# Expert tiles that gather, finish and scatter their own rows, and routing inside the projection's block

### Which function is being tuned?

```python
# x: [2, 2048, 256] f32; 16 heads of 16; relative positions clipped at 128; 8 experts, 256 -> 1024 -> 256
xn = layernorm(x)
scores = (q @ k.T + q . rel_k[clip(j - i)]) / sqrt(16)
w = softmax(scores)
s = (w @ v + w . rel_v[clip(j - i)]) @ Wo.T + bo
expert = argmax(xn @ Wg + bg)                       # one expert for each token
y = gelu_tanh(xn @ W1[expert]) @ W2[expert]
out = x + s * silu(y)
```

### What was edited?

- The routing arithmetic moves into the block of `project`, behind the last logits on the same engines; the barrier between the two is gone, and so are the zero fill of `x_sorted`, the table itself, and `y_sorted`.
- In `attend`, step `hb == 1`, SyncE copies x into the first half of a new DRAM table `x_s` (32 copies of 128 KB, DRAM to DRAM) and GpSimd scatters 32 tiles of token numbers (8 bytes each token) into a table `slots`, filled beforehand with spare numbers. The scatter of xn rows in the last step is gone.
- In `experts`, the projected attention rows go to the second half of `x_s` (8 writes of 512 KB from GpSimd's queue). Each expert tile gathers its rows of xn and later of `x_s`, three buffers deep, computes silu(y) as 0.5 * y * (1 + tanh(y / 2)), multiplies by s, adds x and scatters the result to the output. `finish` is gone. The loops are unrolled, and TensorE waits for the second weights before the first output instead of before the second hidden layer.

```diff
+                link = chain(dve, link_sem)          # project, DVE, behind the last products()
+                dve.wait_ge(vg_evac, TILES)
...
-                sp.wait_ge(zero_set, 1)
-                sp.dma_start(dram["xs"].rearrange("(t p) d -> p t d", p=P), zeros[:, :].unsqueeze(1).to_broadcast([P, XT, D])).then_inc(zeros_out, 16)
...
+                    if hb == 1 and off < TILES:      # attend, SyncE
+                        sp.dma_start(dram["x_s"][off * P:(off + 1) * P, 0, :], x_tok[off * P:(off + 1) * P, :]).then_inc(x_copied, 16)
+                    if hb == 2 and off == 2:
+                        sp.wait_ge(slots_filled, 16 * TILES)
+                        sp.dma_start(slots[:, :, :], dram["slots"].rearrange("(t p) k -> p t k", p=P)).then_inc(slots_in, 16)
...
-                    if at_end(hb) and 0 <= tok < TILES:
-                        k, slot = divmod(tok, GROUP)
-                        pool.wait_ge(row_in[k % 2], 16 * (k // 2 + 1))
-                        pool.indirect_dma_start(out=dram["xs"][:, :], out_offset=bass.IndirectOffsetOnAxis(ap=pos_i[:, tok:tok + 1], axis=0),
-                                                in_=rows[k % 2][:, slot, :], in_offset=None).then_inc(sorted_out[k % 2], 16)
+                    if hb == 1 and off < TILES:
+                        if off == 0:
+                            pool.wait_ge(slots_set, 16)
+                        pool.indirect_dma_start(out=dram["slots"][:, :], out_offset=bass.IndirectOffsetOnAxis(ap=pos_i[:, off:off + 1], axis=0),
+                                                in_=tok_i[:, off, :], in_offset=None).then_inc(slots_filled, 16)
...
+            @block.gpsimd                            # experts
+            def _(pool):
+                def fetch_x(T):
+                    if T < XT:
+                        wait(pool, x_tp, T - RING + 1)
+                        pool.indirect_dma_start(out=xs[T % RING][:, :], out_offset=None, in_=dram["xn"][:, :],
+                                                in_offset=rows_of(dram["xn"], T, 1)).then_inc(xs_in[T % RING], 16)
+                def fetch_x_s(T):
+                    if T < XT:
+                        wait(pool, out_done[T % RING], landed(T) - 16)
+                        pool.indirect_dma_start(out=xg[T % RING][:, :, :].rearrange("p k d -> p (k d)"), out_offset=None,
+                                                in_=dram["x_s"].rearrange("t k d -> t (k d)"),
+                                                in_offset=rows_of(dram["x_s"], T, 1)).then_inc(xg_in[T % RING], 16)
+                def put(T):
+                    pool.wait_ge(res_ready, T + 1)
+                    pool.indirect_dma_start(out=out[:, :], out_offset=rows_of(out, T, 0), in_=xg[T % RING][:, 0, :],
+                                            in_offset=None).then_inc(out_done[T % RING], 16)
+                for T in range(RING):
+                    fetch_x(T)
+                s_tab = dram["x_s"].rearrange("(t p) k d -> p t k d", p=P)
+                for g in range(TILES // SG):
+                    pool.wait_ge(s_ready, SG * (g + 1))
+                    pool.dma_start(s_tab[:, SG * g:SG * (g + 1), 1, :], s_rows[g % 2][:, :, :]).then_inc(s_out[g % 2], 16)
+                for i in range(2):
+                    pool.wait_ge(s_out[i], 16 * (TILES // SG // 2))
+                for T in range(RING - 1):
+                    fetch_x_s(T)
+                for T in range(XT):
+                    fetch_x(T + RING)
+                    fetch_x_s(T + RING - 1)
+                    put(T)
...
+                for T in range(XT):                  # experts, TensorE
+                    e = pe.value_load(expert_i[0:1, T:T + 1], min_val=0, max_val=NE - 1)
                     for half in range(2):
+                        hidden(T, e, half)
+                        if T > 0:
+                            turn_hidden(T - 1, half)
+                    if T + 1 < XT:
+                        turn_x(T + 1)
+                    if T == 1:
+                        pe.wait_ge(w2_in, 16 * NE)
+                    if T > 0:
+                        output(T - 1, e_before)
...
+                def tanh(T):                         # experts, ScalarE
+                    act.wait_ge(y_mm, T + 1)
+                    wait(act, res_ready, T - 1)
+                    nc.scalar.activation(gate[T % 2][:, :], py[:, 0:D], ACT.Tanh, scale=0.5).then_inc(tanh_done, 1)
+                for T in range(XT):
+                    hidden(T)
+                    if T > 0:
+                        tanh(T - 1)
...
+                def finish(T):                       # experts, VectorE
+                    g, r = gate[T % 2], T % RING
+                    dve.wait_ge(tanh_done, T + 1)
+                    nc.vector.scalar_tensor_tensor(g[:, :], g[:, :], 1.0, py[:, 0:D], ALU.add, ALU.mult).then_inc(y_used, 1)
+                    dve.wait_ge(y_used, T + 1)
+                    dve.wait_ge(xg_in[r], landed(T))
+                    nc.vector.scalar_tensor_tensor(g[:, :], g[:, :], 0.5, xg[r][:, 1, :], ALU.mult, ALU.mult).then_inc(gated, 1)
+                    dve.wait_ge(gated, T + 1)
+                    nc.vector.tensor_tensor(xg[r][:, 0, :], g[:, :], xg[r][:, 0, :], ALU.add).then_inc(res_ready, 1)
...
+                for T in range(1, XT):
+                    turn_hidden(T - 1)
+                    turn_x(T + 1)
+                    finish(T - 1)
...
-        finish(nc, io, dram, attn, pos_i, out)
```

More of the change, by code:

```diff
@@ L23 @@
 XT = TILES + NE - 1
+RING = 3
+OUT_ROWS = (TILES + RING) * P
 EPS = 1e-5
@@ L126, in project @@
         pv = [ctx.enter_context(nc.psum_tensor(f"pv{i}", [P, 512], F32)) for i in range(2)]
+        iota_i = sb("iota_i", [P, XT], I32)
+        iota_f = sb("iota_f", [P, XT], F32)
+        iota_e = sb("iota_e", [P, NE], F32)
+        iota_c = sb("iota_c", [P, TILES], F32)
+        before = sb("before", [P, P], BF16)
+        ones = sb("ones", [P, P], BF16)
+        top = sb("top", [P, TILES], F32)
+        eq = sb("eq", [P, TILES, NE], F32)
+        pick = sb("pick", [P, TILES], F32)
+        oh = sb("oh", [P, TILES, NE], BF16)
+        tot = sb("tot", [P, TILES, NE], F32)
+        cum = [sb(f"cum{i}", [P, TILES, NE], F32) for i in range(2)]
+        base = sb("base", [P, TILES, NE], F32)
+        more = sb("more", [P, NE, TILES], F32)
+        nt = sb("nt", [P, NE], F32)
+        end = [sb(f"end{i}", [P, NE], F32) for i in range(2)]
+        first = sb("first", [P, NE], F32)
+        posf = sb("posf", [P, TILES], F32)
+        past = sb("past", [P, XT, NE], F32)
+        expf = sb("expf", [P, XT], F32)
+        pr = ctx.enter_context(nc.psum_tensor("pr", [P, 2, TILES * NE], F32))
+        iota_set = sem("iota_set")
+        tri_set = sem("tri_set")
+        link_sem = sem("route_link")
+        oh_ready = sem("oh_ready")
+        counts_mm = sem("counts_mm")
+        pos_ready = sem("pos_ready")
         x_first = sem("x_first")
@@ L222, in _ @@
                                        pattern=[[-1, P]], channel_multiplier=1).then_inc(ident_set, 1)
+                pool.iota(iota_i[:, :], pattern=[[1, XT]], base=0, channel_multiplier=0).then_inc(iota_set, 1)
+                pool.memset(ones[:, :], 1.0).then_inc(tri_set, 1)
+                pool.memset(before[:, :], 1.0).then_inc(tri_set, 1)
+                pool.wait_ge(tri_set, 2)
+                pool.affine_select(out=before[:, :], in_=before[:, :], compare_op=ALU.is_gt, fill=0.0, base=0,
+                                   pattern=[[1, P]], channel_multiplier=-1).then_inc(tri_set, 1)
                 v_pairs = dram["v"].rearrange("(h b) p i d -> b p h (i d)", b=B)
@@ L328, in _, with over @@
                 products(CHUNKS - 1, 1)
+                link = chain(dve, link_sem)
+                dve.wait_ge(vg_evac, TILES)
+                def over(ap, shape, axis):
+                    return ap.unsqueeze(axis).to_broadcast(shape)
+                TE = [P, TILES, NE]
+                dve.wait_ge(iota_set, 1)
+                link(v.tensor_copy(iota_f[:, :], iota_i[:, :]))
+                v.tensor_scalar(iota_e[:, :], iota_f[:, 0:NE], -float(NE), None, ALU.add)
+                v.tensor_scalar(iota_c[:, :], iota_f[:, 0:TILES], float(P), None, ALU.mult)
@@ new lines, in _ @@
+                link(v.tensor_reduce(top[:, :], lg_all[:, :, :], AX_X, ALU.max))
+                link(v.tensor_tensor(eq[:, :, :], lg_all[:, :, :], over(top[:, :], TE, 2), ALU.is_ge))
+                link(v.tensor_tensor(eq[:, :, :], eq[:, :, :], over(iota_e[:, :], TE, 1), ALU.mult))
+                link(v.tensor_reduce(pick[:, :], eq[:, :, :], AX_X, ALU.min))
+                v.tensor_tensor(oh[:, :, :], over(iota_e[:, :], TE, 1), over(pick[:, :], TE, 2), ALU.is_equal).then_inc(oh_ready, 1)
@@ new lines, in _ @@
+                dve.wait_ge(counts_mm, 1)
+                v.tensor_copy(cum[0][:, :, :], pr[:, 1, :].rearrange("p (t e) -> p t e", e=NE))
```

(246 more changed lines are left out.)

118 lines of the change are left out of this document (17 added, 101 removed).

### What does the profiler show before the change?

One profiled execution on the slowest core, in us unless ns is written; L12 is line 12 of the kernel. 1 busy time (PEld: TensorE's weight loads), 2 busy tenths in 40 slices (PEclk: granted clock), 3 DMA queues, 4 the chain that ended last, 5 costly groups with the idle time before them and its releaser, 6 DMA issues. The chain is left out here.

```text
span 2707.9 us, 48933 instructions
## 1 busy us (share of the span) xinstructions
PE 2427.3 (90%) x15216; PEld 1180.9 (44%) x15217; DVE 1817.5 (67%) x4947; ACT 1746.8 (65%) x3996; POOL 798.7 (29%) x1880
## 2 busy tenths in 40 slices
PE   6828999999999999999999999999999987999991
PEld 3402444444444444444444444444444444666661
DVE  6558777777777777777777777777777752322223
ACT  4514777777777777777777777777777774111111
POOL 1222333333333333333333333333333343000005
PEclk9956999999999999999999999999999998999996
DMA  6648777777777777777677767777777655300005
GB/s 215 194 147 269 227 220 235 237 219 229 239 233 229 233 240 233 220 235 239 217 225 233 235 217 235 238 229 231 236 240 228 213 177 211 123 31 31 31 29 190
DMA packets 364301, 548.10 MB, mean 202 GB/s; under 512 B 24640, under 2 KB 276528, under 8 KB 364080
## 3 DMA queue, kind: packets, MB, share of 16 engines
q1 hardware_dynamic: 356112, 526.45, 62.8%
q0 software_dynamic: 7968, 18.91, 2.3%
HBM read 270.73 MB, written 274.46 MB: 201 GB/s over the span
## 5 line engine op out<-in xcount | busy, mean ns | idle before, releaser
L1088 DVE TENSOR_REDUCE part<-ps 128x1 f32<-128x512 f32 (+3 forms) x2048 | 1188.4, 590 | 445.8 <-PE ps L972 433.7
L1150 ACT ACTIVATE probs_T<-pst 128x512 f32<-128x512 f32 (+3 forms) x2048 | 986.2, 525 | 395.0 <-PE pst L981 392.6
L972 PE MATMUL ps<-k_front,q_front 96*128 96x512 bf16 x2048 | 791.1, 393 | 12.4 <-DVE part L1086 2.1
L930 PE MATMUL pout<-probs_T,v_far 128*32 128x512 f32 (+3 forms) x4864 | 550.8, 533 | 40.8 <-ACT probs_T L1126 31.5
L843 POOL TENSOR_TENSOR left_T<-probs_T,left_mask 128x128 f32<-128x128 f32 x512 | 220.0, 430 | 987.3 <-ACT probs_T L1126 788.2
L972 PEld LDWEIGHTS ps<-k_front,q_front 96*128 96x128 bf16 x2048 | 198.9, 97 | 586.4 <-DVE part L1088 298.3
L981 PE MATMUL pst<-q_back,k_left 102*128 102x512 bf16 (+3 forms) x1024 | 350.0, 343 | 0.9 <-ACT probs_T L1150 0.6
L981 PE MATMUL pst<-q_back,k_right 102*128 102x512 bf16 (+3 forms) x1024 | 348.7, 342 | 0.4
L1163 ACT ACTIVATE band<-band,negm 128x384 f32<-128x384 f32 (+1 forms) x512 | 305.7, 597 | 0.1
L1086 DVE CUSTOM_DVE_ANT_0 band<-ps,band 128x256 f32<-128x256 f32 (+2 forms) x704 | 299.4, 425 | 0.0
L930 PEld LDWEIGHTS pout<-probs_T,v_far 128*32 128x32 f32 x4864 | 174.5, 108 | 238.3 <-issue 211.7
(11 more groups left out here) (156 smaller groups left out, 2191.0 us busy)
## 6 DMA issues: line engine op xcount, KB each, us to landing
rel_scores<-rel SPq DMA_DIRECT2D x128, 1024.0 KB, 7.9
band_probs<-band SPq DMA_DIRECT2D x128, 768.0 KB, 4.3
pwin<-band_probs SPq DMA_DIRECT2D x128, 512.0 KB, 5.8
band<-rel_scores SPq DMA_DIRECT2D x64, 768.0 KB, 6.6
band<-rel_scores SPq DMA_DIRECT2D x64, 576.0 KB, 5.4
w<-in_w_dram SPq DMA_DIRECT2D x16, 1024.0 KB, 12.7
band<-rel_scores SPq DMA_DIRECT2D x64, 128.0 KB, 6.0
q_terms<-terms SPq DMA_DIRECT2D x48, 128.0 KB
```

Source lines behind the costliest of these rows:

```text
L930: return nc.tensor.matmul(pout[32 * g:32 * g + 32, c0:c1], values, probs, start=first, stop=False, skip_group_check=True)
L972: nc.tensor.matmul(ps1[u % 2][:, :], q_front[a.par][:, a.s * P:(a.s + 1) * P], k_front[a.par][:, u * CW:(u + 1) * CW], start=True, stop=Tr ...
L1088: ins = nc.vector.tensor_reduce(peak, src, AX_X, ALU.max)
L1150: ins = nc.scalar.activation(probs_T[t.s % 2][:, u * CW + c0:u * CW + c1], pst[u % 2][:, c0:c1], ACT.Exp, scale=SCALE)
```

### How fast was the old version?

| what | value |
|---|---|
| profiled execution | 2709.98 us, its span 2707.9 us |
| PE busy in the span | 2427.3 us (90%) |
| `project`, PE busy in 0 to 40 / 40 to 80 / 80 to 120 us | 20.00 / 30.40 / 34.93 us |
| DMA share in 40 to 80 us | 0.79, 243 GB/s |
| one head step of `attend`, PE busy in 325 to 450 us | 118.76 of 125 us, DMA share 0.76 |
| last work of `attend` (DVE, L1103) | starts at 2266.73 us, takes 0.42 us |
| first load of `experts` (wo, L1230) | issued at 2272.58 us |
| DMA share in 2290 to 2300 and 2320 to 2330 us | 1.04 (394 GB/s) and 0.25 |
| last 58 us (2650 to 2708), PE busy | 1.24 us |

### Did it help?

Run time went down by 2.4%.

The changed kernel takes 2640.33 us (median, 2637.23 to 2645.5) against 2706.86 us: a ratio of 0.9758, 95% interval 0.9738 to 0.9778. About 66.5 us are gone. The profiled execution took 2641.73 us; its span, from its first instruction to its last, is 2640.0 us against 2707.9 us.

A forecast was written before the change was run, and what follows sets the result against it. The prediction took the expert tiles as bound by TensorE, with the stage behind them hanging on GpSimd's gathers. Its terms summed as 2708 - 49 - 11 - 5 + 3 + 2 = 2648 us, range 2634 to 2662 us.

The forecast's parts named there:

- the largest step: Behind the last expert tile: about 49 of some 57 us go, with an estimated 8 us left exposed for the last tile.
- The tiles hide the new work: Expert tiles: each tile's gathers, tanh, three VectorE operations and scatter fit beside the matmuls; only the last tile's stay exposed.
- The way to the other side: Each of 39 expert tiles waits 2 us for gathers, scatter or table switches: 78 us, time 2726 us; chance of slower 0.03.
- Routing came off the path: Between projection and attention: routing runs inside the projection's block while transfers drain, so about 11 us go.
- the term of 3 us for new traffic in one step of attention: One attention step: the 32 copies and the scatter of token numbers add traffic, costing 3 us.
- The step on the zero fill: Projection: without the 5 MB zero fill, 5 us of the transfer waits (7.3 us ScalarE, 6.8 us VectorE) go.
- The step on the start of the experts: Start of experts: 4 MB of projected rows compete with 16 MB of weights, costing 5 us, of which 3 come back.
- the earlier start: End of attention: nothing waits for the row scatter any more, which gives back 3 us.

### Why was the prediction right, and which of its steps were not?

The forecast was 2648 us and the kernel took 2640.33 us, 66.5 us less than before where 60 us less was forecast. Sign and size held, and so did the amount of the largest step. Two other terms missed, and one gain was not foreseen; they partly made up for each other, so that the number came out so near is in part luck.

**The main cause: a separate last stage is gone.** In the kernel before, a stage of gathers, silu, product, sum and store stood behind the last expert tile, 56.7 us from the last matmul to the end. Now each expert tile finishes its own rows beside the next tile's matmuls, and 7.4 us are left. The forecast said that 49 of 57 us go; the traces show 49.3 us. With the stage left out of the kernel before altogether, the time fell by 53.6 us to 2654.42 us, so the stage accounts for the greater part of the gain of 66.5 us. The reason given, that everything there hung on GpSimd issuing 32 gathers in a row, was only part of it: with plain loads in place of the gathers the kernel before got just 15.6 us shorter, and the transfers then kept the DMA engines full (a share of 1.09 at 351 to 356 GB/s). The overlap with the matmuls is worth far more here (49.3 us) than a faster fetch alone.

**The tiles hide the new work, as forecast.** In 150 us of expert tiles TensorE is busy for all of them, with VectorE at 56.71 us, ScalarE at 29.98 us and GpSimd at 55.14 us. The way to the other side that was named (tiles that wait for gathers, for scatters or for ScalarE's table switches, 2 us each) did not come about: in the two layers of the expert tiles TensorE waits 3.0 us in all for VectorE (1.8 and 1.2 us in two lines), and the trace after has a single table load on ScalarE in the whole stage, at 2315.53 us and ahead of the first gelu; 39 tanh among 78 gelu bring no other.

**Routing came off the path as forecast, and the gain was lost at once.** The forecast took 11 us; between the last logits and the first matmul of attention 13.9 us went. But the term of 3 us for new traffic in one step of attention (the copies of x and the scatter of token numbers) was mis-sized and named the wrong transfers: attention took 12.4 us longer. The cause is the fill of the slot table with spare numbers, 39 KB written by one transfer in 4992 pieces of 8 bytes. It landed 22.5 us after its issue, the 192 KB load of q rows (`q_front`) issued 2.7 us behind it on another queue took 19.8 us, TensorE waited 15.3 us for the q rows (2.8 us in the kernel before), and no engine worked from 188 to 200 us. With the table filled in 128 runs of 312 bytes the transfer landed in 1.9 us, the wait was 2.5 us, the last work of attention came 15.1 us earlier (2251.09 against 2266.19 us), and the kernel took 2629.57 us, 0.9708 of the kernel before against 0.9758. The 32 copies of x that the forecast had charged for cost nothing that shows: with them in place and the fill in long runs, attention took 2091.46 us against 2092.34 us before.

The Trainium skill, in "DMA: Bandwidth & Descriptors", "Rules for kernel authors", says that an access whose last dimension isn't contiguous becomes one descriptor (the order to a DMA engine for one piece) for each element, and should be rearranged. The fill here is a near case and not the same: its last dimension was contiguous, but only one slot's pair of numbers, 8 bytes, long. What the rule advises, to rearrange for longer contiguous runs, agrees with the runs: 22.5 us against 1.9 us for the same 39 KB.

**The step on the zero fill failed.** The forecast took 5 us for the zero fill of 5 MB that falls away. The last logits came at 142.92 us before and at 143.93 us after; over four traces with the fill they lie between 140.84 and 144.14 us, over two without it at 142.59 and 143.93 us. ScalarE's wait of 7.3 us for a transfer did vanish, and by the logits of the 20th of 32 tiles the changed kernel was 4.8 us ahead (96.64 against 101.45 us). But VectorE's wait for the store of normalised rows only moved: it was 6.8 us and ended at 74.41 us before, and was 3.9 us and ended at 100.73 us after, and by the 24th tile the lead was down to 0.4 us (115.03 against 115.42 us). All four traces with the fill have this wait between 72 and 75 us (3.3 to 6.8 us), both without it have it near 100 us (3.5 and 3.9 us). Why the store is late there stays open.

**The step on the start of the experts is not settled.** A net cost of 2 us was forecast; from the last work of attention to the first output matmul the time fell from 62.81 to 61.28 us, but in the run with the table filled in long runs it was 64.27 us. The writes of projected rows do hold up the work while the weights load: VectorE waited 9.0 us for them while projecting. Against that stands the earlier start, as forecast: the first of the 1 MB weight loads is issued 1.8 us behind the start of attention's last work, against 7.7 us before.

**What the forecast did not see: the unrolled loop.** It had no term for the unrolling and took the tiles, with TensorE busy for 143.41 of 150 us, as bound by TensorE, without a reason for the missing 6.6 us. These were the turn of TensorE's hardware loop, an idle time of 0.7 to 0.8 us in front of the first matmul of each pair of tiles, which the trace puts down to "issue": it shows nothing that the engine waited for. From the first output matmul to the last it is 16.6 us less after the change; with TensorE's loop alone unrolled in the kernel before, it was 14.4 us less there, and the whole kernel took 2697.1 us, 7 to 15 us less. So the forecast came near by a sum in which 16.6 us that were not seen stood against two misses the other way: 12.4 us lost in attention where 3 were forecast, and 1.0 us lost in the projection where 5 were to be won.

On branches, the Trainium skill, in "Advanced Engine Details and Errata", "Control Flow Timing", states about 108 ns for a compare and branch. A turn of the loop cost TensorE several times that here, 0.81 us a pair (16.99 against 16.18 us), so one such branch by itself does not account for it; beside the branch the unrolling also took away the wait counts and indices worked out from the loop's counter, and no run parts the two.

### What carries over to other kernels?

A stage that only post-processes tiles is worth moving into the loop that makes them when the engine that paces the loop is not needed for it: here 56.7 us behind the last matmul became one tile's tail of 7.4 us. Count the pieces of a small table's transfer, and not only its bytes, and look at what shares the DMA engines with it at that moment: 39 KB cost this kernel some 11 us. Where a trace shows idle time put down to "issue" at the same place of every loop turn, try unrolling the pacing engine's loop alone; here that brought back 14.4 us. A wait that vanishes in one place is won only if it does not come back later: the projection was 4.8 us ahead without the zero fill, and lost it to a later wait.

### What was not expected of the hardware?

- 39 KB in 4992 pieces of 8 bytes, counted by the access pattern (the trace shows 96 packets on that queue), took 22.5 us to land, and a 192 KB load issued 2.7 us behind it on another queue took 19.8 us; in 128 runs of 312 bytes the 39 KB took 1.9 us and the same load 8.1 us.
- One turn of a hardware loop, two expert tiles long, cost TensorE 0.81 us (16.99 against 16.18 us unrolled), although the trace shows nothing that it waited for.
- A copy of 4 MB from DRAM to DRAM, added to a head step of attention together with 32 small scatters (DMA share 0.89 instead of 0.76 in 325 to 450 us), left TensorE's busy time at 118.78 us against 118.76 us.
